# Transposing token rows and quantised activations by DMA instead of on TensorE in a ternary mixture-of-experts kernel

## The chip, the cores and the metric

The kernel runs on one core of one Trainium2 chip. The metric is the device time of one execution in microseconds (us), as the median of several runs. The engines are PE (TensorE), DVE (VectorE), ACT (ScalarE), POOL (GpSimd) and SP (SyncE); 16 DMA engines serve the core.

## What is computed

`x` holds 4 x 512 tokens of 512 numbers. A first layer adds a learned adjacency matrix to it (a thresholded similarity of a context). The second layer, which the change touches, is a mixture of 8 experts with ternary weights and activations rounded to 8 bits. Cut to what matters:

```python
h = layernorm(x1)                                   # x1: x after the first layer, 2048 tokens x 512
probs = softmax(h @ router_w.T); top_w, top_i = top_k(probs, 2)
top_w = top_w / sum(top_w)
def bitlinear(x, w):                                # weights to -1, 0, 1; activations to -128..127
    return activation_quant(x) @ weight_quant(w).T
for e in range(8):                                  # gate_w, up_w: 1024 x 512; down_w: 512 x 1024
    act = bitlinear(h, up_w[e]) * square(relu(bitlinear(h, gate_w[e])))
    out += combine[:, e] * bitlinear(act, down_w[e])
result = x1 + out
```

## The kernel before

**Stages.** For the first 290 us the kernel loads the 24 weight matrices, finds their scales, rounds them and keeps them in memory as bf16, while it does the first layer, the normalisation and the router. Then it sorts tokens: each token goes to its two experts, and each expert's tokens are padded to tiles of 128, 39 tiles in all (`TILES`). The expert stage runs over these 39 tiles one after another, and takes the rest of the time.

**One expert tile, i.** POOL gathers its 128 token rows, quantised earlier, by an indirect DMA into one of four buffers `xr` (`gather`, L471); a row has 512 bf16 numbers and ten more for scales. PE transposes the row block in 4 pieces of 128 x 128 into PSUM bank 4 (`rows_T`, L627), ACT copies the result to `xT` (`copy_xT`, L841, two buffers). PE multiplies it with gate and up, 16 matmuls in two halves of 512 columns (`gate_up`, L643). Per half ACT takes relu (L817) and square (L821), and DVE multiplies with up (`product`, L1258). DVE then finds each row's largest magnitude (L1265), works out the scale (L1266 to L1268), scales and rounds (L1269, L1272) into `aq` (two buffers), and writes the output scale (L1275); `rows_in` (L1250, L1253) reads the scalars of the next tile's rows between the two products. PE transposes `aq` in 8 pieces into bank 5 (`act_T`, L653), ACT copies that to `aT` (`copy_T`, L827, two buffers), PE multiplies with down, 8 matmuls (`down`, L663). ACT scales the result into `y_sb` (`scale_y`, L835, two buffers), and POOL adds the rows into the output by an indirect DMA with addition (`add`, L479).

**Order.** It is written out by hand on each engine. PE runs `rows_T(i+1)`, `gate_up(i)`, `act_T(i-1)`, `down(i-2)`. ACT runs `copy_xT(i+1)`, `squares(i)`, `copy_T(i-1)`, `scale_y(i-2)`. POOL runs `gather(i+6)`, `add(i)`, and each add waits until the add before it has landed, because two tiles may hold the same token. `scale_y(i)` waits until add i-2 has landed, which frees its buffer. A gather waits until PE has transposed the rows of four tiles before and DVE has read their scalars. SP loads the rounded weights of experts 4 to 7 when the expert four before is done; 4 experts fit in SBUF. DVE runs the tiles in a loop of four steps, PE and ACT have theirs written out.

```python
def add(i):
    if i:
        pool.wait_ge(s_added, 16 * i)
    pool.wait_ge(s_y_copied, 2 + i + 1)
```

## Time and profile before

| what | us |
|---|---|
| median of 3 runs | 571.03 |
| lowest and highest | 568.76, 572.78 |
| the profiled execution | 574.43 |
| its span, first to last instruction | 572.6 |

A span row gives busy time and its share. A "busy" PE is an upper bound, since matmuls are pipelined. "Idle before" is the time in which an engine stood still ahead of an instruction, with what ended it. The granted clock is the share of full speed that TensorE was given.

### The profile page before, as it was taken

The numbers are of one execution on the slowest core, as the hardware profiler recorded it, in microseconds if no ns is written. First come the engines' busy times: TensorE is split into PE (matmuls) and PEld (weight loads), VectorE is DVE, ScalarE is ACT, GpSimd is POOL, SyncE is SP. The second block draws the span as 40 slices with busy tenths as digits, with TensorE's granted clock in tenths as the row PEclk, the third lists the DMA queues.
The fourth block names the chain that finished last, engine by engine and source line by source line (L and its number), as shares of the span: only waits on it lengthen the run. The fifth ranks groups of instructions, "written<-read, shape, count | busy, mean of one in ns | idle before, by whom it ended". The sixth has DMA issues, their size and how long they took to land. (4 is left out here: it accounts for less than half of the span.)

```text
span 572.6 us, 8327 instructions
## 1 busy us (share of the span) xinstructions
PE 367.7 (64%) x1982; PEld 198.9 (35%) x1982; DVE 439.5 (77%) x1072; ACT 365.4 (64%) x441; POOL 136.1 (24%) x126
## 2 busy tenths in 40 slices
PE   5910000100909458288535899989999999999970
PEld 2300000100505135155333455534444455554530
DVE  3899989987557979656786788858788888888850
ACT  2665656763675875744793777748677777787740
POOL 3000100100101011000024234435354545445222
PEclk9975555555867698678855999989999999999987
DMA  6955999999395988993044995756777453453422
GB/s 208 392 246 207 388 402 417 427 425 373 118 395 203 391 311 334 403 411 150 1 150 144 388 371 133 196 135 92 203 230 180 72 84 60 81 84 58 55 38 37
DMA packets 25141, 128.70 MB, mean 225 GB/s; under 512 B 3152, under 2 KB 3408, under 8 KB 16912
## 3 DMA queue, kind: packets, MB, share of 16 engines
q1 hardware_dynamic: 11328, 80.89, 36.8%
q0 software_dynamic: 11664, 43.14, 28.6%
q10 hardware_dynamic: 2112, 4.19, 2.0%
q8 instruction: 20, 0.33, 0.2%
q14 instruction: 17, 0.14, 0.1%
HBM read 86.10 MB, written 42.12 MB: 224 GB/s over the span
## 5 line engine op out<-in xcount | busy, mean ns | idle before, releaser
L643 PE MATMUL bank<-arena_w,arena 128*128 x624 | 144.4, 385 | 3.4 <-DVE arena L1258 1.7
L707 ACT ACTIVATE w_junk<-arena_w 128x4096 int8<-128x4096 f32 x24 | 86.7, 3613 | 56.6 <-DMA arena_w<-downT_in 25.3
L479 POOL DMA_INDIRECT out<-arena,tile_tokens x39 | 67.3, 1726 | 129.2 <-DMA out<-arena,tile_tokens 102.3
L643 PEld LDWEIGHTS bank<-arena_w,arena 128*128 128x128 bf16 x624 | 60.4, 99 | 71.4 <-issue 9.2
L1258 DVE TENSOR_TENSOR arena<-bank,arena 128x512 f32<-128x512 f32 x78 | 53.6, 687 | 28.8 <-ACT arena L821 28.5
L663 PE MATMUL bank<-arena_w,arena 128*128 x312 | 75.1, 385 | 0.5 <-issue 0.5
L507 PE MATMUL bank<-abs_part,ones_f 128*128 (+1 forms) x48 | 11.9, 317 | 96.3 <-ACT w_junk L707 79.6
L455 POOL DMA_DIRECT2D rounded_weights<-w_out x24 | 19.0, 796 | 228.5 <-DVE w_out L947 228.5
L817 ACT ACTIVATE arena<-bank 128x512 f32<-128x512 f32 x78 | 46.6, 597 | 35.2 <-PE bank L643 35.2
L821 ACT ACTIVATE arena<-arena 128x512 f32<-128x512 f32 x78 | 49.2, 631 | 2.5
L471 POOL DMA_INDIRECT arena<-token_rows,tile_tokens x39 | 42.4, 1086 | 35.0 <-DVEq L1230 14.7
L1265 DVE TENSOR_REDUCE arena<-arena 128x1 f32<-128x1024 f32 x39 | 47.6, 1220 | 4.0
L715 ACT ACTIVATE w_out<-arena_w,wscale 128x4096 int16<-128x4096 f32 x12 | 44.3, 3703 | 9.6 <-DVE wscale L932 6.8
L835 ACT ACTIVATE arena<-bank,arena 128x512 f32<-128x512 f32 x39 | 26.8, 688 | 33.9 <-DMA out<-arena,tile_tokens 27.5
L507 PEld LDWEIGHTS bank<-abs_part,ones_f 128*128 128x128 f32 x48 | 11.0, 277 | 100.6 <-issue 97.2
L541 PE MATMUL bank<-arena 128*128 (+1 forms) x32 | 23.5, 903 | 34.8 <-DVEq L1075 34.8
L998 DVE TENSOR_SCALAR_CACHE_REDUCE arena<-arena_w,now 128x512 f32<-128x512 f32 x64 | 43.8, 741 | 0.1
L827 ACT COPY arena<-bank 128x1024 bf16<-128x1024 bf16 x39 | 38.8, 995 | 3.8 <-PE bank L653 3.8
L663 PEld LDWEIGHTS bank<-arena_w,arena 128*128 128x128 bf16 x312 | 29.5, 99 | 29.5 <-issue 2.9
L1269 DVE TENSOR_SCALAR arena<-arena 128x1024 f32<-128x1024 f32 x39 | 30.5, 781 | 1.4
L947 DVE TENSOR_SCALAR w_out<-w_out 128x4096 bf16<-128x4096 int16 x24 | 29.3, 1229 | 2.6 <-ACT w_out L715 2.1
L940 DVE TENSOR_SCALAR w_out<-arena_w,wscale 128x4096 int16<-128x4096 f32 x12 | 28.2, 2351 | 3.7 <-DMA rounded_weights<-w_out 3.3
(208 smaller groups left out, 582.4 us busy)
## 6 DMA issues: line engine op xcount, KB each, us to landing
rounded_weights<-w_out POOLq DMA_DIRECT2D x24, 1024.0 KB, 11.5
arena_w<-gateT_in SPq DMA_DIRECT2D x8, 2048.0 KB, 9.5
arena_w<-upT_in SPq DMA_DIRECT2D x8, 2048.0 KB, 10.8
arena_w<-downT_in SPq DMA_DIRECT2D x8, 2048.0 KB, 12.0
arena_w<-rounded_weights SPq DMA_DIRECT2D x16, 1024.0 KB, 8.1
arena_w<-rounded_weights SPq DMA_DIRECT2D x16, 512.0 KB, 8.1
arena<-x_in SPq DMA_DIRECT2D x4, 1024.0 KB, 7.7
out<-arena ACTq DMA_DIRECT2D x4, 1024.0 KB, 8.6
```

The source lines that it names most:

```text
L471: pool.indirect_dma_start(xr_f[i % ROWS_AHEAD], None, rows_dram[:, :], bass.IndirectOffsetOnAxis(ap=tile_tokens[:, i:i + 1], axis=0)).then ...
L479: pool.indirect_dma_start(sums[:, :], bass.IndirectOffsetOnAxis(ap=tile_tokens[:, i:i + 1], axis=0), y_sb[i % 2], None, compute_op=ALU.add ...
L643: last = nc.tensor.matmul(bank[2 * hf + m][:, :], xT[par][:, k, :], slot_w[:, bass.ds(at + (m * WLEN + k * I + hf * 512), 512)], start=(k ...
L663: last = nc.tensor.matmul(bank[6 + par][:, :], aT[par][:, k, :], slot_w[:, bass.ds(at + (2 * WLEN + k * H), H)], start=(k == 0), stop=(k = ...
L707: nc.scalar.activation(into, stage[s], ACT.Abs, accum_out=abs_part[:, bass.ds(k, 1)]).then_inc(s_abs, 1)
L715: nc.scalar.activation(w_out[s][:, :], stage[s], ACT.Copy, scale=wscale[:, bass.ds(k, 1)]).then_inc(s_w8[s], 1)
L817: nc.scalar.activation(relu_sb[hf], bank[2 * hf][:, :], ACT.Relu).then_inc(s_act_order, 1)
L821: nc.scalar.activation(sq_sb[hf], relu_sb[hf], ACT.Square).then_inc(s_sq, 1)
L827: nc.scalar.copy(aT[par].rearrange("p k n -> p (k n)"), bank[5][:, :].bitcast(BF16)).then_inc(s_at_copied, 1)
L998: chain.note(V.tensor_scalar(junk[i % RT], sim[:, i, :], now[:, 0, i:i + 1], None, ALU.is_gt, ALU.add, accum_out=now[:, 1, i:i + 1]))
L1258: V.tensor_tensor(act_sb[:, hf * 512:(hf + 1) * 512], bank[2 * hf + 1][:, :], sq_sb[hf], ALU.mult).then_inc(s_act, 1)
L1265: chain(V.tensor_reduce(top, act_sb, AX.X, ALU.max, apply_absolute_value=True))
```

## The change

The 12 transposes per tile on PE and the two copies on ACT go. In their place ACT's queue issues two transposing DMAs per tile, each from SBUF to SBUF: `xr` to `xT` (128 x 512 bf16, 128 KB) ahead of the squares of the tile before, and `aq` to `aT` (128 x 1024 bf16, 256 KB) behind the squares of the tile after. PE's `gate_up` and `down` wait for their landing, and so do POOL's gather of four tiles later and DVE's next write to the same `aq` buffer. `xT` and `aT` start at multiples of 32 bytes. DVE's loop over the tiles is written out.

```diff
--- before.py
+++ after.py
@@ -210,6 +210,7 @@
         used[0] = 0
         xr_f = [carve(ROW) for _ in range(ROWS_AHEAD)]
         xr = [v.bitcast(BF16) for v in xr_f]
+        used[0] = -(-used[0] // 8) * 8
         xT = [carve(H // 2).bitcast(BF16).rearrange("p (k n) -> p k n", k=KH) for _ in range(2)]
         relu_sb = [carve(512) for _ in range(2)]
 
@@ -227,6 +228,7 @@
         act_sb = carve(I)
         act_r = carve(I)
         aq = [carve(I // 2).bitcast(BF16) for _ in range(2)]
+        used[0] = -(-used[0] // 8) * 8
         aT = [carve(I // 2).bitcast(BF16).rearrange("p (k n) -> p k n", k=KI) for _ in range(2)]
         y_sb = [carve(H) for _ in range(2)]
         fs = [carve(1) for _ in range(2)]
@@ -292,14 +294,12 @@
         s_down_in = sem("experts_down_expanded")
         s_xr_in = [sem(f"routed_rows_in{s}") for s in range(ROWS_AHEAD)]
         s_rows_read = sem("routed_rows_scalars_read")
-        s_xt = sem("routed_transposed")
-        s_xt_copied = sem("routed_transpose_copied")
+        s_xT_in = [sem(f"routed_transposed{u}") for u in range(2)]
         s_gu = sem("gate_up_halves")
         s_sq = sem("relu_squared_halves")
         s_act = sem("activated_halves")
         s_aq = sem("activated_quantised")
-        s_at = sem("activated_transposed")
-        s_at_copied = sem("activated_transpose_copied")
+        s_aT_in = [sem(f"activated_transposed{u}") for u in range(2)]
         s_y = sem("down_done")
         s_osc = sem("out_scales")
         s_y_copied = sem("expert_rows_ready")
@@ -466,7 +466,7 @@
 
             def gather(i):
                 if i >= ROWS_AHEAD:
-                    pool.wait_ge(s_xt, i - ROWS_AHEAD + 1)
+                    pool.wait_ge(s_xT_in[i % 2], 16 * ((i - ROWS_AHEAD) // 2) + 16)
                     pool.wait_ge(s_rows_read, i - ROWS_AHEAD + 1)
                 pool.indirect_dma_start(
                     xr_f[i % ROWS_AHEAD], None, rows_dram[:, :],
@@ -613,28 +613,17 @@
             last.then_inc(s_places, 1)
 
 
-            xT_bank = bank[4][:, 0:H // 2].bitcast(BF16)
-            aT_bank = bank[5][:, :].bitcast(BF16)
             pe.wait_ge(s_tables, 1)
 
             def expert(i):
                 return pe.value_load(tab_i[0:1, bass.ds(i, 1)], min_val=0, max_val=E - 1)
-
-            def rows_T(i):
-                pe.wait_ge(s_xr_in[i % ROWS_AHEAD], 16 * (i // ROWS_AHEAD) + 16)
-                pe.wait_ge(s_xt_copied, i)
-                for k in range(KH):
-                    last = nc.tensor.transpose(xT_bank[:, k * P:(k + 1) * P],
-                                               xr[i % ROWS_AHEAD][:, k * P:(k + 1) * P],
-                                               ident_b[:, :])
-                last.then_inc(s_xt, 1)
 
             def gate_up(i, par, e, unit=1):
 
                 at = (e & ((EXPERTS_IN - 1) * unit)) * (MATS * WLEN // unit)
                 pe.wait_ge(s_gate_up_in, e * (32 // unit) + 32)
                 pe.wait_ge(s_down_in, e * (32 // unit) + 32)
-                pe.wait_ge(s_xt_copied, i + 1)
+                pe.wait_ge(s_xT_in[par], 16 * (i // 2) + 16)
                 for hf in range(2):
                     if not (isinstance(i, int) and i == 0):
                         pe.wait_ge(s_act, 2 * i - 1 + hf)
@@ -646,17 +635,9 @@
                                 start=(k == 0), stop=(k == KH - 1))
                     last.then_inc(s_gu, 1)
 
-            def act_T(i, par):
-                pe.wait_ge(s_aq, i + 1)
-                pe.wait_ge(s_at_copied, i)
-                for k in range(KI):
-                    last = nc.tensor.transpose(aT_bank[:, k * P:(k + 1) * P], aq[par][:, k * P:(k + 1) * P],
-                                               ident_b[:, :])
-                last.then_inc(s_at, 1)
-
             def down(i, par, e, unit=1):
                 at = (e & ((EXPERTS_IN - 1) * unit)) * (MATS * WLEN // unit)
-                pe.wait_ge(s_at_copied, i + 1)
+                pe.wait_ge(s_aT_in[par], 16 * (i // 2) + 16)
                 if not (isinstance(i, int) and i < 2):
                     pe.wait_ge(s_y_copied, 2 + i - 1)
                 for k in range(KI):
@@ -668,24 +649,16 @@
             words = nc.values_load_multi_w_load_instructions(
                 pair_words[0:1, 0, 0:PAIRS], engines=[mybir.EngineType.PE], min_val=0,
                 max_val=EXPERTS_IN * SLOT_B - 1, bass_reorder=False)[1]
-            rows_T(0)
-            rows_T(1)
             gate_up(0, 0, expert(0))
-            rows_T(2)
             gate_up(1, 1, expert(1))
-            act_T(0, 0)
             for j in range(PAIRS):
                 for u, (e_unit, slot_unit) in enumerate(((EXPERT_A, SLOT_A), (EXPERT_B, SLOT_B))):
                     i = LOOP_FROM + 2 * j + u
-                    rows_T(i + 1)
                     gate_up(i, u, words[j] & ((E - 1) * e_unit), e_unit)
-                    act_T(i - 1, 1 - u)
                     down(i - 2, u, words[j], slot_unit)
             i = TILES - 1
             gate_up(i, 0, expert(i))
-            act_T(i - 1, 1)
             down(i - 2, 0, expert(i - 2))
-            act_T(i, 0)
             down(i - 1, 1, expert(i - 1))
             down(i, 0, expert(i))
 
@@ -820,11 +793,11 @@
                         act.wait_ge(s_act, 2 * i - 1 + hf)
                     nc.scalar.activation(sq_sb[hf], relu_sb[hf], ACT.Square).then_inc(s_sq, 1)
 
-            def copy_T(i, par):
-                act.wait_ge(s_at, i + 1)
+            def transposed(i, par):
+                act.wait_ge(s_aq, i + 1)
                 if not (isinstance(i, int) and i < 2):
                     act.wait_ge(s_y, 1 + i - 1)
-                nc.scalar.copy(aT[par].rearrange("p k n -> p (k n)"), bank[5][:, :].bitcast(BF16)).then_inc(s_at_copied, 1)
+                act.dma_start_transpose(aT[par], aq[par]).then_inc(s_aT_in[par], 16)
 
             def scale_y(i, par):
                 act.wait_ge(s_y, 1 + i + 1)
@@ -834,28 +807,28 @@
                 act.wait_ge(s_gamma, 1)
                 nc.scalar.activation(y_sb[par], bank[6 + par][:, :], ACT.Copy, scale=osc[par]).then_inc(s_y_copied, 1)
 
-            def copy_xT(i, par):
-                act.wait_ge(s_xt, i + 1)
+            def rows_transposed(i, par):
+                act.wait_ge(s_xr_in[i % ROWS_AHEAD], 16 * (i // ROWS_AHEAD) + 16)
                 if not (isinstance(i, int) and i < 2):
                     act.wait_ge(s_gu, 2 * i - 2)
-                nc.scalar.copy(xT[par].rearrange("p k n -> p (k n)"), bank[4][:, 0:H // 2].bitcast(BF16)).then_inc(s_xt_copied, 1)
-
-            copy_xT(0, 0)
-            copy_xT(1, 1)
+                act.dma_start_transpose(xT[par], xr[i % ROWS_AHEAD][:, 0:H]).then_inc(s_xT_in[par], 16)
+
+            rows_transposed(0, 0)
+            rows_transposed(1, 1)
             squares(0)
-            copy_xT(2, 0)
+            rows_transposed(2, 0)
             squares(1)
-            copy_T(0, 0)
+            transposed(0, 0)
             for i in range(LOOP_FROM, LOOP_TO):
-                copy_xT(i + 1, (i + 1) % 2)
+                rows_transposed(i + 1, (i + 1) % 2)
                 squares(i)
-                copy_T(i - 1, (i + 1) % 2)
+                transposed(i - 1, (i + 1) % 2)
                 scale_y(i - 2, i % 2)
             i = TILES - 1
             squares(i)
-            copy_T(i - 1, 1)
+            transposed(i - 1, 1)
             scale_y(i - 2, 0)
-            copy_T(i, 0)
+            transposed(i, 0)
             scale_y(i - 1, 1)
             scale_y(i, 0)
 
@@ -1268,7 +1241,7 @@
                 chain(V.tensor_scalar(k, inv, fs[par], 127.0, ALU.mult, ALU.mult))
                 chain(V.tensor_scalar(act_r, act_sb, k, MAGIC, ALU.mult, ALU.add))
                 if not (isinstance(i, int) and i < 2):
-                    dve.wait_ge(s_at, i - 1)
+                    dve.wait_ge(s_aT_in[par], 16 * (i // 2))
                 V.tensor_scalar(aq[par], act_r, MAGIC, 127.0, ALU.subtract, ALU.min).then_inc(s_aq, 1)
                 if not (isinstance(i, int) and i < 2):
                     dve.wait_ge(s_y_copied, 2 + i - 1)
@@ -1288,16 +1261,10 @@
                 clip(s, LAST_TURN[s] - 1)
             rows_in(0, 0, 0)
             chain.n += 1
-            for i in range(LOOP_FROM):
-                step(i, i)
-            chain.restart()
-            QUADS = (LOOP_TO - LOOP_FROM) // ROWS_AHEAD
-            assert QUADS * ROWS_AHEAD == LOOP_TO - LOOP_FROM
-            with dve.Fori(0, QUADS) as j:
-                for u in range(ROWS_AHEAD):
-                    step(LOOP_FROM + ROWS_AHEAD * j + u, (LOOP_FROM + u) % ROWS_AHEAD)
-                chain.restart()
-            step(TILES - 1, (TILES - 1) % ROWS_AHEAD, more=False)
+            for i in range(TILES):
+                step(i, i, more=(i < TILES - 1))
+                if i % ROWS_AHEAD == 1:
+                    chain.restart()
 
 
 _INS = ["x", "ctxT", "wqT", "wkT", "gamma", "routerT", "gateT", "upT", "downT"]
```

## Rows read from the trace of the kernel before

**Rows 1.** The page: busy us (share of the span) and instructions of each engine.

```profile
PE 367.7 (64%) x1982; PEld 198.9 (35%) x1982; DVE 439.5 (77%) x1072; ACT 365.4 (64%) x441; POOL 136.1 (24%) x126
```

**Rows 2.** Stretches: length, busy PE, PEld, DVE, ACT, POOL; PEclk, DMA share, GB/s.

```profile
311.00:337.00 26.00, 22.90 (x126) 11.02 (x126) 19.02 (x46) 16.40 (x26) 7.59 (x9) 0.92 1.01 388
337.00:375.00 38.00, 38.00 (x234) 19.30 (x233) 32.51 (x78) 25.74 (x41) 13.93 (x10) 1.00 0.70 196
375.00:447.00 72.00, 67.04 (x394) 33.02 (x392) 56.55 (x133) 49.32 (x80) 32.65 (x23) 0.98 0.66 164
447.00:515.00 68.00, 67.69 (x421) 34.65 (x419) 57.54 (x138) 53.05 (x84) 33.94 (x26) 1.00 0.48 77
```

**Rows 3.** The chain of waits, one expert tile: start us, length us, what.

```profile
494.61 0.45 PE bank L653 x8
495.05 1.73 PE bank L663 x8
496.78 0.22 PE bank L627 x4
497.00 3.45 PE bank L643 x16
```

**Rows 4.** The lines of the add and the gather: ns min/median/max, waits, landing.

```profile
L479 POOL DMA_INDIRECT out<-arena,tile_tokens x39: 1552/1674/2017, 331.1 to 564.4; - x39
...
  DMA out<-arena,tile_tokens: 102.3, 33
...
DMA to landing us min/median/max: 4.4/5.0/10.7
...
L471 POOL DMA_INDIRECT arena<-token_rows,tile_tokens x39: 947/998/1984, 305.1 to 524.0; - x39
...
DMA to landing us min/median/max: 2.8/4.3/13.8
```

**Rows 5.** Timeline of POOL, adds 0, 29 and 38: start us, length us, line.

```profile
331.06 1.95 POOL L479 DMA_INDIRECT out<-arena,tile_tokens  x1 [5.75 <-ACT arena L835]
...
510.12 1.83 POOL L479 DMA_INDIRECT out<-arena,tile_tokens  x1 [2.08 <-DMA out<-arena,tile_tokens]
...
564.39 1.55 POOL L479 DMA_INDIRECT out<-arena,tile_tokens  x1 [3.62 <-DMA out<-arena,tile_tokens]
```

**Rows 6.** Who waited for whom: us in total, times, longest us.

```profile
ACT arena L835 <- DMA out<-arena,tile_tokens: 27.5, 15, 5.2
```

**Rows 7.** Timeline of DVE, start and end of one tile's work.

```profile
507.63 0.69 DVE L1258 TENSOR_TENSOR arena<-bank,arena 128x512 f32<-128x512 f32 x1 [0.49 <-ACT arena L821]
...
512.70 0.21 DVE L1253 TENSOR_SCALAR arena<-arena 128x1 f32<-128x1 f32 x1
```

**Rows 8.** Timeline of ACT, a part of one tile.

```profile
509.13 0.58 ACT L841 COPY arena<-bank 128x512 bf16<-128x512 bf16 x1
...
512.22 0.60 ACT L817 ACTIVATE arena<-bank 128x512 f32<-128x512 f32 x1 [0.47 <-PE bank L643]
512.85 0.63 ACT L821 ACTIVATE arena<-arena 128x512 f32<-128x512 f32 x1
513.38 0.99 ACT L827 COPY arena<-bank 128x1024 bf16<-128x1024 bf16 x1
514.39 0.69 ACT L835 ACTIVATE arena<-bank,arena 128x512 f32<-128x512 f32 x1
```

**Rows 9.** ACT's plain DMA by its line (ns); loads of 256 KB (us to landing).

```profile
L749 ACTq DMA_DIRECT2D out<-arena x4: 378/378/421, 168.0 to 229.6; - x4
...
arena<-ctxT_in SPq DMA_DIRECT2D x4, 256.0 KB, 3.8
```

**Rows 10.** The chain of waits, start and end of the stage.

```profile
305.07 3.63 DMA arena<-token_rows,tile_tokens
...
311.68 5.24 PE bank L643 x16
...
553.18 0.62 PE bank L653 x8
```

## The prediction

> **What bounds the kernel now.** I read the page's busy shares first [rows 1]: PE 64%, DVE 77%, ACT 64% over the whole span, which names no bound, since the span mixes stages. The change touches only the expert stage, so the table of stretches comes next [rows 2]. From 337 to 375 us and from 447 to 515 us PE is busy for practically all of each stretch at the full granted clock (1.00, which is the 2.4 GHz level); from 375 to 447 us it is busy for 67.0 of 72 us. The DMA share falls from 1.01 in the first stretch to 0.70, 0.66 and 0.48 as the weight loads thin out.
>
> The chain of waits shows what one expert tile costs PE [rows 3]: 0.45 us for the 8 transposes of the activations (L653), 1.73 for down (L663), 0.22 for the 4 transposes of the rows (L627), 3.45 for gate and up (L643): a period of 5.85 us. Of this 0.67 us are the transposes that go.
>
> A second chain runs beside it. The adds into the output (L479) wait for one another's landing: 33 of 39 found POOL idle for a DMA of their own kind, 102.3 us in all, and each took 4.4 to 10.7 us to land, 5.0 in the middle [rows 4]. The adds' own starts give its pace [rows 5]: number 0 at 331.06 us, number 29 at 510.12, number 38 at 564.39. That is 6.17 us per tile over the first 29 and 6.03 over the last 9, while an undisturbed landing and the wake-up behind it would allow 5.2 (5.0 and an estimated 0.2). So for three quarters of the stage the add chain is slower than PE and reaches back through ACT: the scaling (L835) waits for the add two tiles before, 27.5 us in all [rows 6]. PE's 5.85 sets the pace only near the end.
>
> DVE is the third. From the start of one product of a second half (L1258, 507.63 us) to the end of the next tile's row scalars (L1253, 512.91 us), after which the same product of the next tile could begin, it has 5.28 us of work in one piece [rows 7]. So DVE's floor is 5.3 us per tile.
>
> **What is removed.** On PE: 12 transposes, 0.67 us per tile, so 5.85 becomes 5.18. Next late would be DVE at 5.3. PE no longer waits for the quantised activations between gate_up and the down of two tiles before. On ACT: the copies of 0.99 (L827) and 0.58 us (L841) [rows 8]. What ACT keeps is 2 x 0.60 (L817), 2 x 0.63 (L821) and 0.69 us (L835), 3.14 us. The bound of PE and the load of ACT both fall. But the add chain gains nothing from either: at most the last 9 tiles can go faster, from 6.03 to 5.3 us, worth 6.6 us. That is the whole prize.
>
> **What is added, issue.** Two transposing DMAs per tile in ACT's order. No row shows one. An engine's queue instruction that moves a plain DMA held ACT's queue for 0.38 us (L749, 1 MB) [rows 9]; an instruction of POOL that makes its own list of row pieces took 1.00 us for a gather of 133 KB (L471) and 1.67 us for an add of 256 KB (L479) [rows 4]. Ends per pair: 0.76 us and, with the longest of each (1.98 and 2.02), 4.0 us. A transpose must be cut into many small pieces by whoever issues it, so I take the rows nearest in kind and size: 1.00 us for the 128 KB of rows and 1.67 us for the 256 KB of activations, 2.67 us. ACT then needs 3.14 + 2.67 = 5.81 us plus some 0.3 us of hops between its waits (an estimate: some five waits, the gaps in [rows 8] being 0.02 to 0.5 us): 6.1 us per tile, more than PE or DVE.
>
> **What is added, landing.** The activations of tile i go out after the squares of tile i+1 and are needed by down(i), after gate_up(i+2). This closes a loop over two tiles: landing L, down 1.73, gate_up 3.45, relu and square of the second half 1.3 us (512.22 to 513.48, [rows 8]), and the next issue of the same buffer. So the period is at least (L + 6.5)/2. L lies between 3.8 us (the 256 KB loads of ctxT) and 10.7 us (the slowest add) [rows 4, 9]; I take the add's median of 5.0, again the same size: 5.75 us. That is hidden under ACT's 6.1. The rows' transpose goes out one gate_up (3.45 us) and one down before it is needed; at the gather's 4.3 us it is hidden. Gathers now wait for it to land, but only the one of four tiles before; if it took more than a period, the add queued behind the gather on POOL would be late.
>
> **What is added, traffic.** 384 KB more per tile on the 16 DMA engines. At the rate of the saturated stretch (388 GB/s at a share of 1.01 [rows 2]) that is 1.0 us of them all. An add is in flight for 5.0 of each 6.17 us, so 0.8 of that falls beside an add. The ends are 0 (it fits into the adds' idle gaps: the share is 0.48 late in the stage) and 1.0 us; I take 0.8, because the add chain has no slack while weights load. It lengthens the first 29 periods to 6.97 us: 29 x 0.8 = 23.2 us. The last 9 run at ACT's 6.1 instead of 6.03: 0.6 us.
>
> **Start and end.** The first gate_up began 2.96 us after the first gather landed (308.70 to 311.66 us) [rows 10]. With 0.4 us for the wake-up and a landing of 4.3 us it is 4.7: +1.8 us, and more if the saturated DMA engines delay it. At the end PE could transpose the last quantised tile at 553.18 us [rows 10], two downs followed, and the last add went out at 564.39, held by the add before [rows 5]. Now down(37) need not wait for that tile; its transpose lands 5.0 us after 553.1, at 558.1, the down takes twice 1.73 us if the idle PE has fallen to the lower clock, scaling and hop 1.5: the add goes at 563.1, -1.3 us.
>
> **The DVE loop** is written out for all 39 tiles. The same instructions run, the restarts stay every four tiles; I cost it at nothing, hidden because ACT and the adds are later, and at a few us at most if its instructions come late from memory.
>
> **Sum.** Against the profiled execution (574.4 us, span 572.6): 574.4 + 23.2 + 0.6 + 1.8 - 1.3 = 598.7. It stands 3.4 us above the median of the runs shown (571.0), so the forecast is 595.3, rounded 595 us. Its own range is 576 (a pair of issues of 0.76 us, a landing of 5.0, 0.25 us of traffic: +7.3 and, with the last nine at 5.75, -2.5) to 612 (a pair of 3.8 us, ACT at 7.2 for all 38 periods, +40.3).
>
> **Rivals.**
>
> *A cheap transpose (0.28).* Both issues cost 0.38 us and land in 3.8 us, with the traffic in the gaps. ACT 4.2, PE 5.18, the loop (3.8 + 6.5)/2 = 5.15, DVE 5.3 us; the first 29 adds stay at 6.17. Then -6.6 in the last nine, -2.5 at the end, +1.0 at the start: 566.3, less 3.4, 563 us. For it speaks that a queue instruction is short whatever its size (1 MB in 0.38 us). Against it, that pieces have to be made. It decides when the pair of issues stays under 2.4 us, the landing under 5.2 us and the adds' landing at 5.0: this is the side on which the change gains.
>
> *ACT pays per block (0.22).* If every 128 x 128 block costs ACT what one plain DMA costs, the pair is 12 x 0.38 = 4.6 us; ACT then needs 8.0 us per tile and paces everything: 38 x 8.0 = 304 against 233.3 us from the first add to the last, +70.7: with start and end 645.6 - 3.4 = 642 us. PE would then idle 2.8 us per tile; should its granted clock fall for that, more is lost, which isn't priced here. The Trainium skill has a rule of this kind (DMA: Bandwidth & Descriptors, Why a DMA increments its semaphore by 16 and not by 1, the table of instruction costs): a transpose from SBUF to SBUF pushed one command per tile, 262,144 sequencer cycles for 8,192 tiles, and 631 per small instruction. With tiles of 16 x 128 and 1.2 GHz that is an estimate of 3.6 us per pair, ACT 7.0 us and some 604 us in all. The trace of before shows no transposing DMA and can't confirm it.
>
> *The landing is long (0.12).* The blocks go one after another, or queue behind the adds: L = 10.7 us as the slowest add. The loop gives (10.7 + 6.5)/2 = 8.6 us per tile, 38 x 8.6 = 327, +93.5 us: 665 us. For it: small pieces, two streams on the same engines; against it: ordinary 256 KB loads need 3.8 us. The Trainium skill (VectorE: DVE Perf Modes, The three transpose paths) lists 1309 ns for a 128 x 128 block by DMA against 390 ns on TensorE; eight in a row would be an estimate of 10.5 us. This trace has 56 ns per block of L653 (0.45 us for 8, [rows 3]), so TensorE's part is far cheaper here.
>
> **How the numbers follow.** The forecast has 0.38, the cheap transpose 0.28, the price per block 0.22, the long landing 0.12. A measurement of this kernel tells about 1% from no change (565.3 to 576.7 us). The cheap case lies on the edge of that: 0.18 of it faster, 0.10 the same; of the forecast 0.03 is the same and the rest slower, as are the last two. So faster 0.18, same 0.13, slower 0.69. The range goes from 560 (the cheap case with a little more) to 660 (past the price per block; most of the long landing stays out).
>
> **What would show it.** In the changed profile: no L627/L653 transposes and no copies; the two new ACT queue instructions, with some 1.0 and 1.7 us each (0.4 for the cheap case, above 1.5 and 3 for the price per block); ACT, or the adds, named in PE's idle time ahead of gate_up and down; adds landing in 5.8 instead of 5.0 us; adds 0 to 29 at 6.97 us apart. The forecast is wrong if PE is still busy without gaps at 5.2 to 5.4 us per tile, or if the period is 7 us and more, and then ACT's queue time and L tell which rival it is.

## The result and the profile after

| what | us |
|---|---|
| before, median of 4 runs (lowest, highest) | 570.87 (568.76, 572.78) |
| after, median of 4 runs (lowest, highest) | 649.92 (645.71, 653.98) |
| ratio, 95% interval | 1.1385 [1.1277, 1.1493] |
| the profiled execution of after, its span | 646.0, 644.3 |

The change costs 13.9%, 79 us. The forecast was 595 us with a range up to 660: the sign is right, the size is not.

The page of the kernel after: busy us of each engine, then the DMA packets as a whole and by queue (packets, MB, share of 16 engines).

```profile
PE 361.3 (56%) x1495; PEld 178.1 (28%) x1514; DVE 439.4 (68%) x1072; ACT 313.3 (49%) x363; POOL 135.5 (21%) x126
...
DMA packets 87541, 144.01 MB, mean 224 GB/s; under 512 B 65552, under 2 KB 65808, under 8 KB 79312
...
q1 hardware_dynamic: 11328, 80.89, 34.3%
...
q10 hardware_dynamic: 64512, 19.54, 19.3%
```

ACT lost 52 us of work against [rows 1], and no engine is busier than before: what became longer is waiting. The page of before counts 25141 packets, 2112 of them on q10, the queue that ACT issues to, at 2.0% of the 16 engines. Now they are 64512 at 19.3%: 1600 more per tile (384 KB in pieces of 256 bytes are 1536 of them). Their times add up to (0.193 x 644.3 - 0.020 x 572.6) / 39 = 2.9 us of all 16 engines per tile.

The stretches of [rows 2] in the kernel after, and one more: length, busy PE, PEld, DVE, ACT, POOL; PEclk, DMA share, GB/s.

```profile
311.00:337.00 26.00, 8.75 (x31) 3.59 (x32) 11.35 (x28) 4.91 (x8) 4.09 (x5) 0.76 1.01 376
337.00:375.00 38.00, 25.88 (x98) 10.97 (x101) 17.11 (x42) 12.04 (x20) 9.69 (x7) 0.75 0.71 138
375.00:447.00 72.00, 45.27 (x177) 18.95 (x179) 38.53 (x92) 24.14 (x39) 21.24 (x15) 0.83 0.85 142
447.00:515.00 68.00, 52.92 (x209) 22.33 (x214) 44.11 (x106) 27.03 (x45) 23.34 (x18) 0.90 0.96 198
515.00:600.00 85.00, 72.08 (x302) 31.16 (x307) 64.42 (x154) 39.95 (x64) 35.71 (x26) 0.94 0.86 117
```

PE was busy throughout from 337 to 375 us; now it stands still for a third of it, and its granted clock, 1.00 before, is 0.75. The DMA engines are busier (0.85 and 0.96 against 0.66 and 0.48), yet in the third stretch they move fewer bytes: 142 GB/s against 164. Busy engines and few bytes are the mark of small or slow packets.

The chain of waits says what the time went into: by line, "DMA arena<-arena" (the transposing DMAs) has 22.4% of the span, 144 us, where before no such piece was there. It has 15 pieces over 5 us. By the instruction that starts with each, 11 of them are transposes of the activations (99.8 us) and 4 are transposes of the rows (44.3 us). The first five and the last, in order of time; the first and the third are rows:

```profile
320.55 16.34 DMA arena<-arena
...
349.19 15.73 DMA arena<-arena
...
374.81 13.22 DMA arena<-arena
...
400.36 9.70 DMA arena<-arena
...
418.07 15.80 DMA arena<-arena
...
625.50 5.20 DMA arena<-arena
```

The landings cost more than the wait for them. After one, PE's work itself is slow; the same chain, gate and up (L632) and down (L644) right after a landing, then the same two where PE had been busy just before:

```profile
388.47 5.98 PE bank L632 x16
...
410.30 3.59 PE bank L644 x8
...
510.67 1.73 PE bank L644 x8
512.39 3.47 PE bank L632 x16
```

The granted clock is 0.50 from 388.5 to 391 and 0.51 from 410.4 to 413.8 us, the 1.2 GHz level, and 1.00 from 510.7 to 515.8. Taking 0.216 us for each matmul of the chain from 336 to 640 us (3.45 / 16), what its PE pieces take beyond that is an estimate of some 25 us, against 2 in the kernel before: about a third of the loss is this clock, and the slow pieces stand behind waits for a landing.

Who waited for whom (us in total, times, longest us). In the new numbering L644 is down, L632 gate and up, L808 the scaling, L479 the add, L471 the gather, L1245 DVE's write of the quantised activations:

```profile
POOL out L479 <- ACT arena L808: 109.6, 19, 14.9
...
POOL out L479 <- DMA out<-arena,tile_tokens: 73.9, 19, 8.3
...
PE bank L644 <- DMA arena<-arena: 60.6, 16, 11.6
...
PE bank L632 <- DMA arena<-arena: 25.8, 5, 10.6
...
POOL arena L471 <- DMA arena<-arena: 11.0, 2, 7.8
```

The add used to wait for the add before it, 33 times of 39 [rows 4]. Half of them now wait for the scaling instead, since it and the down before it are late. And 16 downs wait for the activations' transpose, 60.6 us, and 5 gate_ups for the rows', 25.8 us. The two new instructions, by their lines (ns min/median/max): L800 for the activations, L814 for the rows, with the landing of L814.

```profile
L800 ACTq DMA_TRANSPOSE arena<-arena x39: 1247/1344/7611, 327.4 to 625.5; - x39
```

```profile
L814 ACTq DMA_TRANSPOSE arena<-arena x39: 1203/1226/7602, 308.3 to 610.9; - x39
...
DMA to landing us min/median/max: 2.4/4.2/16.3
```

The adds 0, 29 and 38, as in [rows 5]:

```profile
346.29 1.90 POOL L479 DMA_INDIRECT out<-arena,tile_tokens  x1 [7.15 <-ACT arena L808]
...
577.00 2.01 POOL L479 DMA_INDIRECT out<-arena,tile_tokens  x1 [3.64 <-ACT arena L808]
...
636.03 1.55 POOL L479 DMA_INDIRECT out<-arena,tile_tokens  x1 [4.27 <-ACT arena L808]
```

They split the loss of the profiled executions (644.3 - 572.6 = 71.7 us): the first add is 15.2 us later, and the 38 periods take 289.7 instead of 233.3 us, 56.4 more (7.95 us per tile for the first 29, 6.56 for the last nine). Behind the last add nothing changed.

Last, the DMA queues from 420 to 432 us, inside the landing of 15.80 us:

```profile
DMA packets 1640, 1.55 MB, mean 129 GB/s; under 512 B 1313, under 2 KB 1313, under 8 KB 1640
...
q1 hardware_dynamic: 287, 1.05, 58.0%
q10 hardware_dynamic: 1269, 0.32, 38.7%
```

q1 carries the weight loads. Its packets take 0.580 x 16 x 12 us / 287 = 388 ns each, those of the transposes 59 ns; the engines are full at 129 GB/s, a third of what they moved from 311 to 337 us. So the first theory after the result, A: the landing of the activations' transpose closes PE's loop over two tiles, and where weights load it takes two or three times the 5.0 us that I assumed, because its small packets share the engines with the loads. (All shares are sums of packet times. They can overlap on an engine: here they add up to 1.13. So a packet's time runs from its start to its end and can hold waiting.)

### The profile page after: what moved, and what is told of

It reads as the page before. It is cut to its first block, busy times and chain, and to the rows that moved or that the text cites. A ratio compares the mean times of both kernels' runs of the same rounds, so it can differ in the third digit from the quotient of the medians.

```text
span 644.3 us, 7059 instructions
## 1 busy us (share of the span) xinstructions
PE 361.3 (56%) x1495; PEld 178.1 (28%) x1514; DVE 439.4 (68%) x1072; ACT 313.3 (49%) x363; POOL 135.5 (21%) x126
## 3 DMA queue, kind: packets, MB, share of 16 engines
q10 hardware_dynamic: 64512, 19.54, 19.3%
## 4 chain that ended last, share of the span: by engine, by line
DMA 24%; PE 22%; DVE 3%; ACT 2%; issue 2%; ACTq 0%; POOLq 0%; POOL 0%; DVEq 0%; SPq 0%
DMA arena<-arena 22%; PE bank L632 14%; PE bank L644 7%; ACT arena L790 1%; DMA arena_w<-rounded_weights 1%; PE bank L610 1%; DMA out<-arena,tile_tokens 1%; DMA arena<-token_rows,tile_tokens 0%; ACTq L800 0%; DVE arena L1238 0%; DVE arena L1176 0%; DVE arena L1231 0%; DVE arena L1242 0%; POOLq L96 0%; ACT arena L794 0%
## 5 line engine op out<-in xcount | busy, mean ns | idle before, releaser
L632 PE MATMUL bank<-arena_w,arena 128*128 x612 | 153.2, 405 | 38.1 <-DMA arena<-arena 25.8
L644 PE MATMUL bank<-arena_w,arena 128*128 x305 | 86.0, 428 | 61.6 <-DMA arena<-arena 60.6
L479 POOL DMA_INDIRECT out<-arena,tile_tokens x39 | 68.1, 1746 | 188.1 <-ACT arena L808 109.6
L632 PEld LDWEIGHTS bank<-arena_w,arena 128*128 128x128 bf16 x624 | 64.9, 104 | 124.4 <-issue 64.4
L790 ACT ACTIVATE arena<-bank 128x512 f32<-128x512 f32 x78 | 46.5, 596 | 107.1 <-PE bank L632 94.3
L808 ACT ACTIVATE arena<-bank,arena 128x512 f32<-128x512 f32 x39 | 26.8, 687 | 99.7 <-PE bank L644 85.0
L644 PEld LDWEIGHTS bank<-arena_w,arena 128*128 128x128 bf16 x312 | 32.7, 105 | 108.4 <-issue 82.7
L471 POOL DMA_INDIRECT arena<-token_rows,tile_tokens x39 | 40.5, 1038 | 48.5 <-issue 22.8
L1245 DVE TENSOR_SCALAR arena<-arena 128x1024 bf16<-128x1024 f32 x39 | 27.3, 700 | 8.8 <-DMA arena<-arena 7.6
## 6 DMA issues: line engine op xcount, KB each, us to landing
arena_w<-rounded_weights SPq DMA_DIRECT2D x16, 512.0 KB, 10.7
```

Of the source, the lines that this page charges most:

```text
L471: pool.indirect_dma_start(xr_f[i % ROWS_AHEAD], None, rows_dram[:, :], bass.IndirectOffsetOnAxis(ap=tile_tokens[:, i:i + 1], axis=0)).then ...
L479: pool.indirect_dma_start(sums[:, :], bass.IndirectOffsetOnAxis(ap=tile_tokens[:, i:i + 1], axis=0), y_sb[i % 2], None, compute_op=ALU.add ...
L632: last = nc.tensor.matmul(bank[2 * hf + m][:, :], xT[par][:, k, :], slot_w[:, bass.ds(at + (m * WLEN + k * I + hf * 512), 512)], start=(k ...
L644: last = nc.tensor.matmul(bank[6 + par][:, :], aT[par][:, k, :], slot_w[:, bass.ds(at + (2 * WLEN + k * H), H)], start=(k == 0), stop=(k = ...
L790: nc.scalar.activation(relu_sb[hf], bank[2 * hf][:, :], ACT.Relu).then_inc(s_act_order, 1)
```

## The experiments

Each ratio is to the kernel before on the same chip. The expectations were written with the theories as they stood at that time; A is always that the transposes' landing is the loss and the loads make it long. Line numbers shift by a few from kernel to kernel. Diffs are against the kernel after unless another is named.

**Which transpose?** Undo one half at a time. First the activations back to PE and ACT, the rows by DMA:

```diff
-                pe.wait_ge(s_aT_in[par], 16 * (i // 2) + 16)
+                pe.wait_ge(s_at_copied, i + 1)
...
+                    act_T(i - 1, 1 - u)
...
-                act.dma_start_transpose(aT[par], aq[par]).then_inc(s_aT_in[par], 16)
+                nc.scalar.copy(aT[par].rearrange("p k n -> p (k n)"), bank[5][:, :].bitcast(BF16)).then_inc(s_at_copied, 1)
```

> The activations go back to PE and ACT's copy; only the rows are transposed by a DMA. Theory A (the landing of the activations' transpose closes a loop over two tiles, (L + 6.5)/2, and L is 5 to 16 us because each DMA engine takes one 256-byte packet of it in turn with one packet of every other transfer): that loop is gone, the rows have more than a tile of slack, and what is left is a later start: 575 to 590 us. Theory B (ACT's issue time paces): ACT needs 3.14 + 1.0 + 1.25 us, so 571 us, with nothing at the start. Theory C (the transposes' traffic slows the add chain in proportion to bytes): a third of the 79 us stays, 597 us.

Measured: 611.64 us, 1.0666 [1.059, 1.0741]. That is more than any of the theories had; A was 22 us too low at its upper end. Then the other half (the rows back to PE, the activations by DMA, the mirror image of that diff):

> The rows go back to PE and ACT's copy; only the activations are transposed by a DMA. Theory A: the loop stays, but the rows' packets no longer stand ahead of the activations' in the same queue, 64 instead of 96 packets per engine and tile: L some 7 us in the mean, period 6.8 us, 600 to 620 us. Theory B: ACT needs 3.14 + 0.58 + 1.25 us, 571 to 580 us. Theory C: two thirds of the 79 us stay, 624 us.

Measured: 619.96 us, 1.0813 [1.0728, 1.0898], at A's upper end and near C's 624. PE's waits for a transpose, of the one and of the other kernel:

```profile
PE bank L634 <- DMA arena<-arena: 56.9, 11, 12.4
```

```profile
PE bank L655 <- DMA arena<-arena: 65.7, 19, 11.1
```

Either alone costs 7 to 8%, both 14%. The rows' transpose goes out only one gate_up and one down (5.2 us) before it is needed, and that doesn't cover landings of up to 12 us either. So A had missed that the rows close a loop of their own.

**Do the weight loads make it long?** The loads of experts 4 to 7 cut to a thirty-second of a gate or up matrix and a sixteenth of half a down matrix, after and before:

```diff
-                    sp.dma_start(slot_w[:, o:o + WLEN], w_dram[k, :, :]).then_inc(s_gate_up_in, 16)
+                    n = WLEN if e < EXPERTS_IN else WLEN // 32
+                    sp.dma_start(slot_w[:, o:o + n], w_dram[k, :, 0:n]).then_inc(s_gate_up_in, 16)
...
```

> The changed kernel, with the loads of the weights of experts 4 to 7 cut to a thirty-second of their bytes (gate and up) and a sixteenth (down), so those experts compute with other numbers. Theory A: the landings of 9 to 16 us between 345 and 480 us fall to the 5 to 6.5 us of the late tiles, period 6.0 to 6.3 us, 590 to 600 us; the late start stays. Theory B: no change but for less waiting at the queue, 640 us or more. Theory C: adds land faster, 630 us.

> The kernel before with the same loads cut, as a control: adds land in 5 us throughout and PE paces at 5.85 us from the start, 557 to 565 us.

Measured: after 593.08 us, 1.037 [1.0287, 1.0454]; before 566.82, 0.9882 [0.9812, 0.9952]. So between kernels with thin loads the change costs 26 us, with full ones 79: two thirds of the loss need the loads of experts 4 to 7. A had given 590 to 600 and 557 to 565, so the second is 2 us above it. The loads of the first four experts are still there, and the longest landing left, 14.33 us at 307.86, lies beside them.

**Is it the size of the loads' packets?** The rounded weights kept so that they load in packets of 1 KB instead of 8 and 4 KB, after and before:

```diff
-    w_dram = nc.dram_tensor("rounded_weights", [NW, P, WLEN], BF16)
+    w_dram = nc.dram_tensor("rounded_weights", [NW, 8, P, WLEN // 8], BF16)
...
```

> The changed kernel, with the rounded weights kept in eight pieces, so that the loads of experts 0 to 7 go in packets of 1 KB instead of 8 KB; as many bytes as before. Theory A (each DMA engine takes one packet of a transpose in turn with one packet of another transfer, so a 256-byte packet waits for what the other's packet takes, 0.33 us at 8 KB): a wait of some 0.05 us takes the place of 0.33, landings beside the loads fall from 16 to some 7 us, 595 to 615 us. Theory D (the engines share by bytes, so a transpose waits for its share of a busy engine): landings stay at 9 to 16 us, 650 us. Stores of the weights in small packets may cost a few us in the first stage.

> The kernel before with the same 1 KB pieces, as a control: 565 to 578 us. Theory A lets the adds land faster beside the loads (their 2 KB packets wait less), some 4 us less in the expert stage; the stores may cost that again.

Measured: 640.18 us, 1.1243 [1.1205, 1.1281], and 572.96, 1.0057 [1.0011, 1.0102]. A's form "a small packet waits behind a large one" fell: packets an eighth or a quarter as large gain only some 10 us of the 79. What is left is their bytes, or that loads are in flight at all; no run separates these two.

**Is it the depth of the loop?** The down one tile later, three buffers for the quantised activations, their transpose and the scales; both transposes by DMA, and the same with the rows on PE:

```diff
-                    down(i - 2, u, words[j], slot_unit)
+                    down(i - 3, 1 - u, words[j], slot_unit)
...
```

> The changed kernel with down one tile later (three buffers of activations, quantised and transposed): the loop of the activations' landing goes over three tiles, (L + 6.5)/3. The rows' transpose keeps its slack of about one tile. Theory A: what the activations cost goes, what the rows cost alone (39 us in the kernel with the rows alone) stays, and both share the queue: 605 to 625 us. Theory B (ACT paces): 650 us, unchanged. Theory C (traffic on the add chain): 650 us.

> Rows back on PE, activations by DMA and down one tile later. Theory A: landings up to 16 us allow (16 + 6.5)/3 = 7.5 us per tile beside the loads and 4.1 us later, so what is left is the add chain and PE at 5.4 us: 568 to 582 us, against 620 us for the same kernel without the extra tile of depth. Theory B: ACT needs 5.0 us, no change by depth, 620 us. Theory C: 620 us.

Measured: 652.75 us (its runs spread from 642.84 to 668.00, so only the median is given) and 618.55 (610.91 to 627.38). Depth alone gains nothing: 650 and 620 without it, where A had 605 to 625 and 568 to 582. The second kernel's rows show what happens. ACT's queue instruction, the scaling and the add behind it, and the DMA queues from 380 to 390 us:

```profile
380.06 16.31 ACTq L823 DMA_TRANSPOSE arena<-arena  x1
399.04 0.69 ACT L831 ACTIVATE arena<-bank,arena 128x512 f32<-128x512 f32 x1 [18.40 <-DMA out<-arena,tile_tokens]
```

```profile
399.14 1.58 POOL L482 DMA_INDIRECT out<-arena,tile_tokens  x1 [22.81 <-DMA out<-arena,tile_tokens]
```

```profile
DMA packets 907, 0.96 MB, mean 96 GB/s; under 512 B 708, under 2 KB 708, under 8 KB 873
...
q10 hardware_dynamic: 676, 0.17, 70.2%
q0 software_dynamic: 108, 0.22, 39.7%
q1 hardware_dynamic: 122, 0.56, 37.6%
```

Beside the loads a transposing packet of 256 bytes takes 0.702 x 16 x 10 us / 676 = 166 ns in the mean and a load's 493 ns; the engines are full and move 96 GB/s. The issue, 1.25 us at the least, holds ACT's queue for 16.31 us here (and for 13.99 at 331.06). But the wait that ended last is another: the add that went out at 373.46 us took 25.4 us to land, where the slowest add of the kernel before took 10.7, and both the scaling and the next add stood behind it. So transposes beside loads slow the adds as well. That more depth only lets transposes overlap loads longer is a reading of these rows and was not tested by itself.

**Is it transposing, or two more DMAs per tile?** Three kernels with plain DMAs at the same places. First one piece per partition and DMA, nothing transposed:

```diff
-                act.dma_start_transpose(aT[par], aq[par]).then_inc(s_aT_in[par], 16)
+                act.dma_start(aT[par].rearrange("p k n -> p (k n)"), aq[par]).then_inc(s_aT_in[par], 16)
...
```

> As the run above, with pieces of 2 KB and 1 KB, one per partition (the data are moved untransposed, so the experts compute with other numbers). Theories E and F both: few packets, no transposing, 564 to 578 us; the bound is then the add chain and DVE, and the gain that the change could bring at most can be read off. If ordinary traffic of 384 KB per tile is what costs: 585 us or more.

Then the same bytes as pieces of 256 bytes, 1536 per tile, as many as a transpose has, from a table in SBUF:

> The changed kernel, but each transposing DMA is a plain one that moves as many bytes in as many pieces of 256 bytes to the same place (from a constant tile, so the experts compute with other numbers). Theory F (it is the transposing that costs: its packets hold the DMA engines for one another, and loads, gathers and adds beside them are slowed): 572 to 595 us. Theory E (it is the number of small packets, 1536 per tile, and their place in the queues): 630 to 650 us.

And the first one with ACT held by a copy of 0.8 us ahead of each DMA, as a transpose's longer issue would:

> The run above with ACT held by a copy of some 0.8 us ahead of each of the two DMAs, in place of the 0.85 us by which a transposing DMA is longer in its queue than a plain one (1.25 against 0.38 us). Theory B (issue time on ACT paces): ACT needs 3.14 + 0.76 + 1.7 + 0.3 = 5.9 us, above PE's 5.2, so 8 to 15 us more than the run above. Theories E and F: the add chain hides it, within 5 us of the run above.

Measured: 588.94 us, 1.0333 [1.0253, 1.0412]; 625.89, 1.1001 [1.0906, 1.1096]; 598.05, 1.0431 [1.0298, 1.0563]. Theories E and F had the first too low (564 to 578 us); it lies where I had put the case that 384 KB of ordinary traffic are what costs (585 or more). Two plain DMAs per tile at these places cost 3%, by issue, traffic and landing together; no run separates these. The second lies between E's 630 and F's 595, and the third is 9 us above the first, as B had it. It is a ladder: 571 with nothing, 589 with two plain DMAs, 626 with the same bytes in small pieces, 650 with transposes. Most of the loss, 55 of 79 us, needs no transposing, and beside loads the plain pieces land late too: up to 12.7 us for the activations' and 15.0 for the rows'. The last step, 24 us, is the transposing itself. Of it some 9 us may be the issue: 1.34 and 1.23 us against 0.60 for small pieces and 0.47 for large ones, and holding ACT for 0.8 us more cost 9 us (its interval overlaps that of the kernel without).

**Depth again, with plain pieces.** The kernel with the rows on PE, its activations now moved in plain pieces of 256 bytes, at the old depth and one tile deeper:

> Rows by PE; the activations' transpose is replaced by a plain DMA of as many bytes in 1024 pieces of 256 bytes (from a constant tile, so the experts compute with other numbers). It stands to the 620 us of the kernel that transposes only the activations as the plain twin of both stood to the changed kernel (626 against 650). Theory A (waiting in turn for small packets, a loop over two tiles): 600 to 612 us. Theory F (the transposing): 575 to 590 us.

> The same plain DMA in the kernel with down one tile later. Theory A+F (the landing loop is real, but transposes beside loads slow all traffic and hold ACT's queue, so that depth only lets them pile up): plain pieces don't do that, so depth recovers most: 572 to 585 us, 20 us or more below the run without depth. Theory E (the small packets use the engines' time, whatever the depth): as without depth, 600 us or more.

Measured: 612.03 us, 1.0712 [1.0638, 1.0786], and 585.95, 1.0256 [1.0185, 1.0326]. Here depth gives back 26 us. Both times lie just above what A and A+F had at most. At the old depth the transposing itself costs the activations only 8 us (620 against 612); one tile deeper it costs 33 (619 against 586). The DMA queues of the deeper one from 375 to 385 us, again beside a load:

```profile
DMA packets 2535, 2.82 MB, mean 282 GB/s; under 512 B 2144, under 2 KB 2144, under 8 KB 2304
...
q1 hardware_dynamic: 262, 1.88, 49.5%
q10 hardware_dynamic: 2080, 0.52, 25.9%
```

Plain pieces of the same size take 0.259 x 16 x 10 us / 2080 = 20 ns, load packets 302 ns, and the engines move 282 GB/s, three times as much. The 10 us shown of the transposing kernel are its worst. Over the whole run the pages give 0.159 x 16 x 613.8 us / 43296 = 36 ns and 0.100 x 16 x 584.5 us / 42672 = 22 ns for a packet of q10. And these are means. Packet by packet the middle one takes 18 ns in both windows; but of the 676 transposing ones 154 took over 200 ns, the longest 6.2 us, and of the 2080 plain ones none took over 45 ns. The adds of this deeper kernel landed in 10.3 us at most, not 25.4. So what sets the transposing kernel's trace apart is a few packets that stall beside loads, those of the transposes and those of the loads and adds; most of its packets are as quick as plain ones. Plain pieces are not free of the held queue either: one issue was held for 7.08 us.

**Depth again, with thin loads.** The deeper kernel, rows on PE, activations by transposing DMA, with the thin loads of above:

> Transposed activations, down one tile later, and the loads of experts 4 to 7 cut to a thirty-second and a sixteenth (other numbers for those experts). Theory A+F: with few loads in the way the transposes neither slow the rest nor hold ACT, so depth now hides them: 572 to 585 us, of which 5 to 10 us above the kernel before with thin loads (567) come from the loads of experts 2 and 3. Theory E: 595 us or more.

Measured: 567.66 us, 0.9883 [0.9842, 0.9923], less than A+F had and the same as before with thin loads (0.9882). With thin loads and one tile deeper the transposing DMA of the activations costs nothing in sum. In its middle stretch PE is busy for 69 of 72 us at the full clock although the DMA share is 0.85:

```profile
375.00:447.00 72.00, 68.98 (x352) 32.22 (x352) 63.86 (x151) 45.04 (x75) 34.10 (x25) 1.00 0.85 123
```

**DVE's loop alone**, written out in the kernel before:

```diff
-            with dve.Fori(0, QUADS) as j:
...
+            for i in range(TILES):
+                step(i, i, more=(i < TILES - 1))
```

> The kernel before with nothing but DVE's loop written out: 568 to 574 us by every theory; if the longer program of DVE costs instruction fetches, a few us more.

Measured: 571.42 us, 1.0005 [0.9964, 1.0046]. It plays no part.

**A version that uses it.** Rows on PE throughout, the down one tile later, the activations of tiles 0 to 19 transposed by PE and from tile 20 on, when most loads are done, by DMA; beside it the control that has PE transpose them all. Diff against the deeper kernel with the rows on PE:

```diff
+            def act_T(i):
+                if i >= BY_DMA:
+                    return
...
-                act.dma_start_transpose(aT[i % 3], aq[i % 3]).then_inc(s_aT_in[i % 3], 16)
+                if i < BY_DMA:
+                    nc.scalar.copy(aT[i % 3].rearrange("p k n -> p (k n)"), bank[5][:, :].bitcast(BF16)).then_inc(s_at_copied, 1)
+                else:
+                    act.dma_start_transpose(aT[i % 3], aq[i % 3]).then_inc(s_aT_in[i % 3], 16)
```

> Both transposes on TensorE, with ScalarE's copies, as in the kernel before, but the down projection one tile later (three buffers for the quantised activations, their transpose and the scales). What the kernel before waits for at each tile's end is the chain of 6.17 us from add to add, 5.93 with thin loads. If that chain is the bound, depth changes it little: 565 to 572 us. Where depth alone helps (theory B: the transposes cost nothing and only the depth of the loop was short, before too) 550 to 560.

> The kernel e16_hybrid39 with the activations of tiles 20 to 38, from where most weight loads are done, transposed by DMA; those of tiles 0 to 19 by TensorE. Theory A (a transposing DMA costs only beside weight loads; without them and one tile deeper its landing is hidden, and 0.67 us of work on TensorE and a copy on ScalarE are saved): from the thin-load run that had 5.60 us per tile against 5.93, 0.3 us for each of 19 tiles, 6 us below e16_hybrid39, so 560 to 566 us and under the kernel before. Theory B (the issue time of 1.2 us on ScalarE and the traffic cost as much as they save, whatever the loads do): the same as e16_hybrid39 within 3 us.

Measured: the control 573.13 us, 0.9998 [0.9961, 1.0034]; the mixed one 566.78, 0.9886 [0.9828, 0.9944]. Against the control and the kernel before it gains 6 us, as A had it, 1.1%: a small difference, but the whole interval lies below 1. Both times are 1 us above what I had given. Adds 21 and 38 of the mixed kernel, then of the control:

```profile
465.64 1.59 POOL L489 DMA_INDIRECT out<-arena,tile_tokens  x1 [2.81 <-DMA out<-arena,tile_tokens]
...
557.71 1.55 POOL L489 DMA_INDIRECT out<-arena,tile_tokens  x1 [3.08 <-DMA out<-arena,tile_tokens]
```

```profile
465.15 1.67 POOL L489 DMA_INDIRECT out<-arena,tile_tokens  x1 [2.25 <-DMA out<-arena,tile_tokens]
...
564.82 1.55 POOL L489 DMA_INDIRECT out<-arena,tile_tokens  x1 [3.16 <-DMA out<-arena,tile_tokens]
```

17 periods take 92.1 against 99.7 us: 5.42 and 5.86 us per tile. The 5.86 are PE's old period of [rows 3]. The 5.42 are PE's period without the activations' transposes, 3.45 + 1.73 + 0.22 = 5.40 (the rows are still transposed by PE). The chain of the mixed kernel has just these pieces, one tile of them:

```profile
468.21 3.45 PE bank L653 x16
471.66 1.73 PE bank L678 x8
473.39 0.22 PE bank L637 x4
```

So the prize of the change is real where little is being loaded. That it is lost in tiles 0 to 19 is shown by the kernels that transpose all tiles by DMA.

## Why the prediction was wrong as to size, step by step

- *What bounds before*: the add chain, then PE at 5.85 us late. The control bears the late bound out (5.86), and thin loads alone made the kernel before 1.2% faster, which fits an add chain that is slowed partly by the loads.
- *Issue*, 1.00 + 1.67 us: measured 1.23 + 1.34 as medians, 2.57 against 2.67. The sum was right, but partly by luck: I had let the price grow with the size, and it hardly does. And ACT did not become the bound that the forecast saw in it at 6.1 us per tile: it waits for PE (L790 for L632, 94.3 us in all). What was missing is that the issue isn't a constant: up to 7.6 us beside loads, 16.3 in the deeper kernel.
- *Landing of the activations*: this step failed. The loop (L + 6.5)/2 was the right kind. Put into it, the mean pace of 7.62 us asks for L = 8.7, where I took 5.0, the median of the adds, from a row that mixes loads and no loads. The chain has 15.7, 9.7 and 15.8 us for the activations' first three pieces, 9.1 in the mean of its 11, and 5.2 at the end. The two landings that I called hidden are what the 56 us hang on: alone the activations' cost 47 us. The L of 8.7 also holds PE's lower clock, since the 6.5 us are at the full one.
- *Landing of the rows*, "hidden at 4.3 us": the median is 4.2, and alone it still costs 6.7%, since 5.2 us of cover don't hold landings of 8 to 12 us beside the loads. Wrong for the same reason.
- *PE's clock*: the sum had it at nothing and named it only with one rival, as not priced, and for the last down. The lower level is an estimate of some 25 us of the 72, as above.
- *Traffic*, 0.8 us on each add's landing, 23 us in all: the way was wrong. The adds land in 5.2 us in the middle (5.0 before), the slowest in 14.3 (10.7). The transposes do take more of the engines than the 1.0 us that I worked out, 2.9 us of all 16 per tile; the price falls mostly on their own landing. The Trainium skill (Advanced Engine Details and Errata, X-Bar Transpose (TRN2)) calls such transposes as fast as regular DMAs, with 350 to 400 GB/s expected; here the packets of a tile's 384 KB took 2.9 us of all engines, 136 GB/s, and as plain pieces of the same size (0.133 x 623.0 - 0.020 x 572.6) / 39 = 1.8 us, 215 GB/s, so the trace doesn't agree.
- *Start*, +1.8 us: measured +15.2 at the first add. I noted that full engines delay it and gave that nothing; the chain has 16.34 us for a transpose of rows there, in the stretch with the DMA share of 1.01. *End*, -1.3 us: no change (8.3 against 8.2 us behind the last add's start).
- *DVE's loop* at nothing: right.

The rivals. *A cheap transpose* (563 us): no; but a hidden landing is what the mixed kernel reaches after tile 20, where PE waited 4.7 us in all for a transpose. *ACT pays per block* (642 us): near in time, wrong in kind. Four blocks hold ACT for 1.23 us, eight for 1.34 (the minima are 1.20 and 1.25). The Trainium skill's price per tile (DMA: Bandwidth & Descriptors, Why a DMA increments its semaphore by 16 and not by 1), from which I had estimated 3.6 us per pair, isn't borne out: 2.57, and twice the blocks cost 0.04 to 0.12 us more. (Its 631 cycles per instruction stand there for transposes from HBM, so my use of them was already a stretch.) *The landing is long* (665 us, 0.12): this is what happened, with 8.7 us in the mean instead of 10.7. But not because eight blocks follow one another at the price of one: with few loads the eight land in 5.0 us (the mixed kernel, median). That is about half of what the Trainium skill's 1309 ns per block (VectorE: DVE Perf Modes, The three transpose paths) would make.

What stays open is why some packets stall when transposes and loads are in flight together. The runs show that depth hides the landings with thin loads, and most of them with plain pieces, and not with both transposes and full loads, and that smaller packets of the loads change little; they don't show where in the DMA engines it happens.

## What to carry to other kernels

Before a landing is put on a loop, take its length from the stage where it will run, at that stage's DMA share, and not from the median of a line over all stages: the median (4.2 us) said that it hides, the stretch with loads had up to 16. Add to a standstill of PE what its clock loses after it. Count a transposing DMA as hundreds of small packets and keep it away from large loads; where the engines have room, and with one tile more of depth, it took work from TensorE and ScalarE and gained 0.44 us per tile here. If a deeper pipeline gives nothing back, look which transfers became slower, those of other engines too, and whether the issue itself is held in the queue.

## What the hardware showed unexpectedly

- Beside weight loads, in the worst 10 us of a deeper kernel, packets of 256 bytes took 166 ns in the mean when transposing; in 10 us of its plain twin they took 20 ns; the loads' packets 493 and 302 ns; all engines together moved 96 and 282 GB/s. The middle packet of 256 bytes took 18 ns in both: a few stalled, for up to 6.2 us.
- An add beside a transposing DMA and a load took 25.4 us to land, against 5.2 in the middle.
- The issue of a transposing DMA, 1.2 to 1.4 us for 4 or 8 blocks alike, was held for 7.6 us in the kernel after, and for 14.0 and 16.3 us in a deeper one; a plain DMA of 1024 pieces took 0.60 us and was held once for 7.1.
- Two plain DMAs per tile within SBUF, with 0.47 us of issue each, cost 3.3% when PE's loops waited for their landing.
- After a landing that PE had waited for, the next down took 3.59 us at a granted clock of 0.51, against 1.73 at 1.00.
